# A transformer block's causal attention: row scores regrouped around the weighted sums, with output chunks, additions and the first loads in another order

## The diff under test

In steps from 1 on, the row scores stand at s=3 and s=4 instead of s=3 and s=8: the lone unit of the group begun in the step before, then units 0 and 1, the sums' first part, block 4, the sums' second part, then units 2 and 3. VectorE takes the lone unit's maxima, splits and turns them early in the next step, ahead of units 0 and 1. Places of some output chunks move, and the addition of output tile 0 goes to the start of step 12. At the front there are 15 warm-up matmuls instead of 19, x tiles 2 and 3 are loaded behind four small tensors, one projection piece goes ahead of a transposition, and the norm's product is one matmul of two columns, which GpSimd adds, instead of three of one column; the small constant comes in as the bias of a square. The tables of the down chunks stay.

```diff
-VISITS = [(0, 1), (2, 3, 4)]
+VISITS = [(0, 1), (2, 3)]
 EARLY_VISITS = [(0, 1), (2, 3), (4,)]
-VISIT_AT = [{3: 0, 8: 1}] * NG
+VISIT_AT = [{3: 0, 8: 1}] + [{3: 0, 4: 1}] * (NG - 1)
...
-OUT_STEPS = [(11, 9), (12, 0), (12, 2), (12, 5), (12, 7), (12, 9), (13, 0), (13, 2),
-             (13, 5), (13, 7), (13, 9), (14, 0), (14, 2), (14, 6), (14, 8), (16, 0)]
+OUT_STEPS = [(11, 9), (12, 0), (12, 1), (12, 2), (12, 5), (12, 7), (12, 9), (13, 0),
+             (13, 5), (13, 7), (13, 9), (14, 0), (14, 6), (14, 8), (15, 1), (16, 0)]
 OUT_AT = {}
 for i, (step, s) in enumerate(OUT_STEPS):
     OUT_AT.setdefault(step, []).append((s, i // DC, i % DC))
-LATE_AT = {14: [(4, 4, 0), (5, 5, 0), (7, 6, 0), (9, 7, 0)], 15: [(0, 4, 1), (2, 5, 1), (5, 6, 1), (7, 7, 1)],
+LATE_AT = {14: [(2, 4, 0), (5, 5, 0), (7, 6, 0), (9, 7, 0)], 15: [(0, 4, 1), (2, 5, 1), (5, 6, 1), (7, 7, 1)],
            16: [(1, 4, 2), (4, 5, 2), (4, 6, 2), (5, 7, 2)]}
...
-WARM_UPS = 19
+WARM_UPS = 15
...
-TINY = 1e-30
+TINY = 1e-15
...
             def part_scale(w):
                 pool.wait_ge(normsb_ready, w + 1)
-                nc.gpsimd.tensor_tensor(qkscale[:, w:w + 1], norms[:, w:w + 1], half[:, 0:1], ALU.pow).then_inc(qkscale_ready, 1)
+                nc.gpsimd.tensor_tensor(norm_sums[:, w:w + 1], norms[:, w, 0:1], norms[:, w, 1:2], ALU.add).then_inc(nsum_ready, 1)
+                pool.wait_ge(nsum_ready, w + 1)
+                nc.gpsimd.tensor_tensor(qkscale[:, w:w + 1], norm_sums[:, w:w + 1], half[:, 0:1], ALU.pow).then_inc(qkscale_ready, 1)
...
-            for n in (2, 3):
-                act.dma_start(x_sb[:, n, :], x_t[:, n, :]).then_inc(x_ld[n], 16)
             act.dma_start(bq_sb[:], bq).then_inc(small_ld, 16)
             act.dma_start(bkv_sb[:], bkv).then_inc(small_ld, 16)
             act.dma_start(signs_sb[:].rearrange("p a c k -> p (a c k)"), signs).then_inc(small_ld, 16)
             act.dma_start(bands_sb[:], bands).then_inc(small_ld, 16)
-
-            def squares_of(w, src, dst, scale):
-                nc.scalar.activation(dst, src, ACT.Square, scale=scale, accum_out=squares[:, w:w + 1]).then_inc(squares_ready, 1)
+            for n in (2, 3):
+                act.dma_start(x_sb[:, n, :], x_t[:, n, :]).then_inc(x_ld[n], 16)
+
+            def squares_of(w, src, dst, scale, bias=0.0):
+                nc.scalar.activation(dst, src, ACT.Square, scale=scale, bias=bias, accum_out=squares[:, w:w + 1]).then_inc(squares_ready, 1)
 
             def norm(w):
                 act.wait_ge(norms_ready, w + 1)
-                nc.scalar.activation(norms[:, w:w + 1], ps[:, 6, w:w + 1], ACT.Copy).then_inc(normsb_ready, 1)
+                nc.scalar.activation(norms[:, w, :], ps[:, 6, 2 * w:2 * w + 2], ACT.Copy).then_inc(normsb_ready, 1)
...
-                if k in (DOWN_STEPS + 1, DOWN_STEPS + 2):
+                if DOWN_STEPS <= k < DOWN_STEPS + TT - 1:
                     add_output(k - DOWN_STEPS)
                 if k == NG:
                     add_output(TT - 1)
+                if k and k + EARLY <= NG:
+                    maxima(k + EARLY - 1, LONE)
+                    split_maxima(k + EARLY - 1)
+                    turn_maxima(k + EARLY - 1)
                 if rows:
                     maxima(k + EARLY, 0)
...
-                if k == DOWN_STEPS:
-                    add_output(0)
                 if rows:
                     maxima(k + EARLY, 2)
                     maxima(k + EARLY, 3)
-                    maxima(k + EARLY, LONE)
-                    split_maxima(k + EARLY)
-                    turn_maxima(k + EARLY)
...
                 pe.wait_ge(squares_ready, 2 * (w + 1))
-                for i, part in enumerate((squares[:, 2 * w:2 * w + 1], squares[:, 2 * w + 1:2 * w + 2], tiny[:])):
-                    last = nc.tensor.matmul(ps[:, 6, w:w + 1], ones[:], part, start=i == 0, stop=i == 2)
-                last.then_inc(norms_ready, 1)
+                nc.tensor.matmul(ps[:, 6, 2 * w:2 * w + 2], ones[:], squares[:, 2 * w:2 * w + 2], start=True,
+                                 stop=True).then_inc(norms_ready, 1)
...
             project_piece(1, Q_PIECES[0])
+            project_piece(2, Q_PIECES[0])
             transposes(1)
-            project_piece(2, Q_PIECES[0])
...
                     elif t == TT:
-                        pe.wait_ge(rows_used, NU * NG)
+                        pe.wait_ge(rows_used, NU * NG - 1)
...
                         weighted_sums(k - 1, 1)
+                    if k and k + EARLY <= NG and s == SUMS_AT:
+                        scores_by_row(k + EARLY - 1, LONE)
                     if k + EARLY < NG and s in VISIT_AT[k]:
                         for n in VISITS[VISIT_AT[k][s]]:
                             scores_by_row(k + EARLY, n)
```

More of the change, by code:

```diff
@@ L175, in build @@
         tiny = sb("tiny", [P, 1])
-        norms = sb("norms", [P, 2])
+        norms = sb("norms", [P, 2, 2])
+        norm_sums = sb("norm_sums", [P, 2])
         qkscale = sb("qkscale", [P, 2])
@@ L217, in build @@
             sem("escale_ready"))
+        nsum_ready = sem("nsum_ready")
         q_ready, qf_ready, qh_ready, ql_ready = sem("q_ready"), sem("qf_ready"), sem("qh_ready"), sem("ql_ready")
@@ L499, in _ @@
             act.wait_ge(small_ld, 16 * 4)
+            act.wait_ge(filled, FILLS - 1)
             for m in range(DC):
@@ L502, in _ @@
             squares_of(0, wq_sb[:].rearrange("p c n -> p (c n)"), hbuf[:, 0, 1:3, :].rearrange("p m t -> p (m t)"), (2.0 * D) ** 0.5 / TOP)
-            squares_of(1, bq_sb[:], hbuf[:, 0, 3, 0:DC], 2.0 ** 0.5 / TOP)
+            squares_of(1, bq_sb[:], hbuf[:, 0, 3, 0:DC], 2.0 ** 0.5 / TOP, tiny[:, 0:1])
             turned_x(2)
@@ L524, in _ @@
             squares_of(2, wkv_sb[:].rearrange("p c n -> p (c n)"), hbuf[:, 0, 1, 0:DC * KV], (2.0 * D) ** 0.5 / TOP)
-            squares_of(3, bkv_sb[:], hbuf[:, 0, 3, 0:1], 2.0 ** 0.5 / TOP)
+            squares_of(3, bkv_sb[:], hbuf[:, 0, 3, 0:1], 2.0 ** 0.5 / TOP, tiny[:, 0:1])
             act.wait_ge(tern_done, 2)
```

## What the kernel has to compute

```python
xn = _layernorm(x)                                   # x: (2, 512, 512), float32
q = (xn @ wq_w.T + wq_b).reshape(b, t, 32, 16)
k, v = ...                                           # one key and value head of 16
scores = einsum('bqhd,bkd->bhqk', q, k1) / sqrt(16)
weights = softmax(where(causal, scores, -inf))
attn = einsum('bhqk,bkd->bqhd', weights, v1).reshape(b, t, 512)
# ffn: oct_ternary_linear multiplies by a 512 x 1360 matrix expanded from ternary weights
h = silu(oct_ternary_linear(xn, w_gate)) * oct_ternary_linear(xn, w_up)
out = x + attn @ wo_w.T + wo_b + oct_ternary_linear(h, w_down)
```

## Baseline

| | before |
|---|---|
| median of 3 runs | 298.22 us (298.04 to 298.48) |
| profiled execution, its own time | 299.82 us |
| its span in the profile | 297.4 us |
| TensorE matmul busy | 291.2 us, 98% |
| VectorE busy | 200.9 us, 68% |
| ScalarE busy | 178.4 us, 60% |
| GpSimd busy | 103.8 us, 35% |
| chain that ended last | TensorE 97%, issue 1% |
| granted TensorE clock | full in all 40 slices |
| 240 to 255 us, TensorE busy | 14.60 of 15 us |
| 255 to 270 us, TensorE busy | 13.71 of 15 us |

### Profiler output for the unedited kernel

How to read it: one execution, slowest core, us unless ns; L and a number is a source line. 1 busy time by engine, 2 the same in 40 slices (tenths; PEclk the granted TensorE clock), 3 DMA queues, 4 the chain that set the end, 5 groups by cost and what they waited for, 6 DMA issues and landing times.

```text
span 297.4 us, 8623 instructions
## 1 busy us (share of the span) xinstructions
PE 291.2 (98%) x3634; PEld 145.1 (49%) x3634; DVE 200.9 (68%) x398; ACT 178.4 (60%) x301; POOL 103.8 (35%) x144
## 2 busy tenths in 40 slices
PE   8999999999999999999999999999999999989995
PEld 3897444445544444544445454454445444434432
DVE  3769797644366666659778887789777886752134
ACT  1458967976443333396776768675776666654630
POOL 5220014667444444422343324332342323222310
PEclk9999999999999999999999999999999999999999
DMA  7980002557100000002212221122211220101003
GB/s 225 384 287 1 1 2 84 165 141 226 40 2 2 0 7 2 0 4 74 65 31 58 74 75 50 40 66 74 62 45 48 75 74 4 41 17 60 0 35 141
DMA packets 22295, 20.71 MB, mean 70 GB/s; under 512 B 6128, under 2 KB 19184, under 8 KB 22256
## 3 DMA queue, kind: packets, MB, share of 16 engines
q1 hardware_dynamic: 21392, 19.60, 21.3%
q10 hardware_dynamic: 864, 0.56, 0.6%
HBM read 15.69 MB, written 4.46 MB: 68 GB/s over the span
## 4 chain that ended last, share of the span: by engine, by line
PE 97%; issue 1%; ACT 0%; DVE 0%
PE ps L985 26%; PE ps L1017 13%; PE ps L1095 13%; PE ps L1079 12%; PE ps L1112 9%; PE ps L1060 6%; PE ps L893 5%; PE ps L903 5%; PE ps L1049 3%; PE ps L877 2%; PE ps L885 1%; PE ps L1000 1%; PE ps L916 1%; ACT mgu L591 0%; PE ps L910 0%
## 5 line engine op out<-in xcount | busy, mean ns | idle before, releaser
L777 DVE TENSOR_REDUCE negm<-ps 128x2 f32<-128x1024 f32 (+7 forms) x128 | 88.1, 749 | 19.6 <-PE ps L1060 19.0
L985 PE MATMUL ps<-xhl,mgu 128*128 128x512 f16 (+1 forms) x352 | 78.0, 379 | 0.0
L591 ACT ACTIVATE early<-ps,escale 128x512 f32<-128x512 f32 x80 | 53.2, 686 | 26.2 <-PE ps L1079 26.2
L591 ACT ACTIVATE mgu<-ps,escale 128x512 f32<-128x512 f32 x80 | 53.1, 687 | 24.3 <-PE ps L1079 24.2
L1079 PE MATMUL ps<-raw,kstack 66*128 66x512 f16 (+1 forms) x205 | 60.3, 381 | 0.1
L985 PEld LDWEIGHTS ps<-xhl,mgu 128*128 128x128 f16 (+1 forms) x352 | 34.3, 100 | 39.4 <-issue 1.1
L1017 PE MATMUL ps<-mdT,hbuf 128*128 128x512 f16 (+1 forms) x176 | 52.3, 379 | 0.0
L405 POOL TENSOR_SCALAR_AFFINE_SELECT early<-early 128x512 f32<-128x512 f32 x32 | 20.3, 635 | 54.8 <-ACT early L591 54.7
L384 POOL TENSOR_TENSOR hbuf<-hid,hbuf 128x512 f16<-128x512 f32 (+1 forms) x22 | 25.7, 1168 | 31.4 <-ACT hbuf L546 31.4
L405 POOL TENSOR_SCALAR_AFFINE_SELECT mgu<-mgu 128x512 f32<-128x512 f32 x32 | 20.3, 634 | 46.7 <-ACT mgu L591 46.6
L1112 PE MATMUL ps<-wo_sb,xnT 128*128 128x512 f32 x64 | 31.9, 597 | 1.7 <-issue 1.7
(11 more groups left out here) (112 smaller groups left out, 310.7 us busy)
## 6 DMA issues: line engine op xcount, KB each, us to landing
raw<-q_parts SPq DMA_DIRECT2D x128, 64.0 KB, 2.3
q_parts<-hbuf SPq DMA_DIRECT2D x8, 256.0 KB, 2.3
out<-x_sb SPq DMA_DIRECT2D x8, 256.0 KB, 2.0
early<-wqT SPq DMA_DIRECT2D x4, 256.0 KB, 6.8
x_sb<-x SPq DMA_DIRECT2D x2, 512.0 KB, 9.0
wo_sb<-woT SPq DMA_DIRECT2D x1, 1024.0 KB, 12.6
raw<-wg SPq DMA_DIRECT2D x1, 680.0 KB, 8.1
raw<-wu SPq DMA_DIRECT2D x1, 680.0 KB, 7.7
```

Source lines behind the costliest of these rows:

```text
L591: nc.scalar.activation(dst, ps[:, 4 + s % 2, :].rearrange("p (h q) -> p h q", h=GH), ACT.Exp, scale=escale[:, 0:1]).then_inc(exp_ready, 1)
L777: last = nc.vector.tensor_reduce(negm[:, g % 2, 2 * a:2 * a + 2], src, axis=AX.X, op=ALU.max, negate=True)
L985: last = nc.tensor.matmul(ps[0:rows, bank, :], w[:, c, m * P:m * P + rows], xh[:, c, t], start=c == 0 and h == 0, stop=c == DC - 1 and h == 1)
```

## Forecast, written ahead of the run

TensorE was taken to bound the kernel (busy 98%, 97% of the chain), with ScalarE's exponentials a second limit; 298.2 + 3.8 (steps 1 to 11) - 0.3 (tail) - 0.7 (front) = 301.0 us, stated as 300.9, range 297.6 to 303.0.

## Timing with the edit

Run time went up by 2.9%.

The changed kernel takes 306.88 us (median of 4 runs, 306.73 to 307.31) against 298.35 us before on the same chip (298.04 to 298.70): 8.5 us slower, a ratio of 1.0288 (95% interval 1.0270 to 1.0306). The prediction had forecast slower, at 300.9 us with a range up to 303.0 us; the time lies 3.9 us above that range.

A forecast was written before the change was run, and what follows sets the result against it.

The forecast's parts named there:

- steps 1 to 11: Main loop: regrouped row scores and the added waits for VectorE make these steps about 3.8 us longer in all.
- The empty slot: Block 8 to block 9 at s=8: without row work falls only to 0.65 us, 0.67 saved, TensorE idle about 0.43.
- The limit itself: Column-score blocks: with two score banks, each must come 1.30 us after the block two before, held by ScalarE's exponentials.
- The sums' wait for VectorE: Sums wait for VectorE to read the lone unit; with unit 3's wait for unit 1, an estimated 0.1 us more.
- The wait of unit 3 for unit 1: Row scores beside the sums: unit 3 waits for VectorE's reading of unit 1, within the same estimated 0.1 us.
- Tile shape: Row work moved to s=3 and s=4: one change of tile shape less saves about 0.09 us of its 1.01.
- A step in all: Each step: net +0.25 us from moving the row work, plus an estimated 0.1 us of waiting for VectorE.
- The tail: Steps 12 and 13: long output chunks at s=7 and s=9 cover the gap; about 0.3 us less with other moves.
- The front: Kernel start: four fewer warm-ups save about 0.7 us, first normalised tile ready at 7.30 us, TensorE busy behind them.
- The maxima's way through DRAM: Between steps: the maxima's round trip through DRAM still fits before the next step.
- The way to "faster": Changing tile shape costs some 0.5 us per burst, each step gains 0.1 or more: 296.4 us; over 0.2% faster 0.17.

## Review

### Why the prediction was wrong in size, though right in its direction

**Main cause.** In each step the row scores, a second score product from which VectorE takes the maxima, come in five units; the fifth, the lone unit, uses the bank of the weighted sums. Regrouping them costs 11.1 us: with the rows put back to their old places, and all else of the change kept, the kernel took 295.75 us instead of 306.88. Two waits of TensorE make up nearly all of it. First, the weighted sums now wait for VectorE to read the lone unit out of the bank that they share: 5.8 us in 14 waits, 13 of them of 0.37 to 0.40 us. Second, block 8 of the step (s=8) lost its row work, and TensorE idles there for ScalarE's exponential: 0.38 us in each of 11 steps, 4.2 us. A third, smaller one stands behind block 9, where the next user of the down projection's bank now arrives before VectorE has emptied it: 0.2 us in three steps and 0.3 in a fourth. Together 10.9 us.

**The sum against the measurement.** The terms of the prediction add up to 301.0 us, where it states 300.9. For steps 1 to 11 the prediction had 3.8 us more; it was 8.3 (7.8 in the ten distances from step 1 to step 11, and 0.5 in the step before them). For the tail it had 0.3 us less; it was 1.4 more. For the front it had 0.7 us less; it was an estimated 1.3.

**The empty slot: the size about right, its reading wrong.** The prediction said that blocks of column scores already ran at the limit set by the exponentials, so that taking the row work away from s=8 would save only 0.67 us and leave TensorE idle for 0.43. Blocks 8 to 0 took 1.98 us before and 1.25 after: 0.73 saved, 0.38 idle. Two runs show the idle time directly. Seven down chunks (pieces of the down projection, 0.43 us each) done a second time at s=8 cost 0.5 us in the changed kernel and 2.6 us in the kernel before. And moving only units 2 and 3 back to s=8 gave 302.74 us, 4.1 less, with the sums' wait unchanged at 5.8 us.

The limit itself had been read as 1.30 us from a block to the one after next, off a place near the end of the kernel before where the block at 276.91 follows the one at 275.61. That place shows no wait: the block starts 0.22 us after its neighbour at 276.69, which is plain issue, and the exponential it needs had ended by 276.03 + 0.69 = 276.72:

```profile
276.03 0.69 ACT L591 ACTIVATE mgu<-ps,escale 128x512 f32<-128x512 f32 x1 [0.39 <-PE ps L1079]
```

Where a block does wait, in the changed kernel, the distance is 1.17 us, and what holds the next block is ScalarE's pace of 0.64 us per exponential. That 1.30 was close to twice this pace is luck.

**The sums' wait for VectorE: the term that failed most.** It stood in the sum, together with a wait of unit 3 for VectorE's reading of unit 1 in the same bank, as an estimated 0.1 us per step; it measured 0.37 to 0.40, and 0.90 in the last step with a lone unit. The lone unit was issued just ahead, and from its first product to the sums the chain takes 1.35 us: 0.51 until VectorE starts, 0.69 of reduction, 0.15 until the sums start. Units 0 and 1 cover only part of that. With the lone unit moved to s=8 of its own step, where it is read long before the sums and fills the empty slot, the kernel took 298.34 us: 8.5 of the 11.1 us came back. With it one block earlier in the next step the waits vanished as well, but an extra burst of 0.48 us per step ate most of the gain: 304.62 us. The wait of unit 3 for unit 1 added nothing that can be measured: units 2 and 3 beside the sums took the same 0.79 us with the lone unit ahead of units 0 and 1 or at s=8.

On repeated gaps the Trainium skill ("Perfetto Trace Analysis", Optimization Strategy) says that the same bubble, coming back over a stretch on the engine that should be saturated, can mean too little PSUM for the next tile. The trace agrees: 0.37 us returns in every step because the lone unit and the sums have one bank between them.

**Tile shape: nothing was saved.** The prediction credited 0.09 us per step for one change of tile shape less. From block 8 to block 9 took 1.32 us with three units in between and 1.09 with two, where plain issue is 0.22. So the three units cost 1.10 us at s=8 (1.32 - 0.22) and 0.79 + 0.29 = 1.08 us beside the sums (0.29 is what the stretch from block 3 to the sums grew by, 0.66, less the wait of 0.37). Two units did gain 0.08 us by standing next to the sums (0.79 instead of 0.87 in a burst of their own), but the lone unit cost 0.29 us ahead of units 0 and 1 and 0.23 behind 2 and 3 (1.32 - 1.09), which gave most of it back.

The Trainium skill ("TensorEngine Tiling (Array Packing)", Key Properties) states that a change of tiling mode drains the engine. The 0.31 instead of 0.22 us from a block to the first row product, and the 0.08 us above, agree with it; it is about a tenth of a microsecond each time, too little to pay for the two waits.

**A step in all.** Forecast was 0.35 us more per step, measured 0.71 to 0.74 in two of three steps and 0.92 in every third.

**The tail: wrong sign for the regrouping, too small for the tables.** The prediction put steps 12 and 13, with the other moves, at 0.3 us gained. The regrouping cost 2.9 us over the last four step distances (46.4 us against 43.6 with the rows back), for the sums' wait goes on to the end; the reordered chunks and additions themselves gained 1.5 us there (43.6 against 45.1).

**The front: 0.7 us forecast, more gained.** Only the four warm-ups left out were counted, with the first normalised tile held at its old time. Between the two profiled executions the hidden layer starts 2.1 us earlier: the first transposition comes 1.45 us earlier, each norm product takes 0.14 us instead of 0.59, 0.9 in all, and about 0.2 of the sum is lost on the way. Part of the 1.45 us is chance. In every trace the warm-ups start 0.43 us apart at first and 0.22 us from some point on: after 14 of them in the trace of the kernel before, after 11 in that of the changed one, and anywhere from the 6th to the 14th in the others. Four warm-ups at 0.22 us are 0.9 us of the 1.45. With the rows put back the kernel gained 2.8 us in the medians, of which 1.5 were the tail's, so a typical gain at the front is an estimated 1.3 us. The profiled execution of the kernel before was a long one, 297.4 us from first to last instruction against 296.8 in the median of 13.

The transposition can come earlier only because tile 0 does. VectorE's first statistics start at 3.68 us instead of 4.74; the other trace with the old order of loads has 4.51, and the five other traces with tiles 2 and 3 issued later have 3.56 to 3.74. Up to then the order of the loads is all that differs, but it was not tried by itself.

**The maxima's way through DRAM: right.** It still fits: no wait of TensorE for it shows in the changed kernel.

**The way to "faster".** It asked for changes of tile shape of some 0.5 us per burst. The two places where the traces show it (0.09 us on entering a burst, 0.08 for a burst beside the sums) are a fifth of that or less.

### What to carry to other kernels

When a burst of work is taken out of a place in an interleaved loop, ask what will fill the place: if the neighbouring engine already sets the rhythm, the engine that lost the work only waits, and the work is paid again where it goes. When a producer is moved close ahead of a user of the same bank, add up the whole way through the other engine (start, duration, release) and compare it with the work in between. A slot is best tested by adding work to it: if that is free, it was empty.

### What the hardware showed that was not expected

- A wait can stand inside a busy row. The rows of blocks 8 and 9 were merged into one of 0.90 us, and TensorE read 96% busy although 0.38 us per step were lost there; the distance from start to start (0.52 instead of 0.22 us) shows it.
- A block that waited for the exponential of two blocks back started 1.17 us after that block (202.86 to 204.03); over a run of blocks ScalarE's own pace counts, 3.22 us for five exponentials.
- One product of two float32 columns held TensorE for 0.14 us from start to next start (16.75 to 16.89), three products of one column for 0.59 (18.14 to 18.73).
- The same load of x tile 0, issued at 0.79 us in both kernels, let VectorE start at 3.56 to 3.74 us in six traces where x tiles 2 and 3 were issued behind four small tensors, and at 4.51 and 4.74 us in two where they were issued first.
- The same warm-up products ran at one per 0.43 us and then at one per 0.22 us, and the change of pace came after 6 to 14 of them, at another moment in each execution.
